# Nine of twelve bias table banks and the second batch's normalised x ahead of the first scores, and one load for the keys' stack

## The edit

Nine table banks stand ahead of the first scores and three at units 1, 2 and 3. Three of the nine reuse banks that earlier ones had, so each waits for an exponential. The shifted bias rows arrive under two semaphores, and a matmul reads only the half of the partitions that its heads lie in. TensorE does banks 0 and 1 ahead of the first turn of queries, and the others around the turns and peels. VectorE computes batch 1's mean and root on their own ahead of the norms of queries and keys, and the moments of all other batches, 24 row tiles, behind them. ScalarE makes batch 1's normalised x and two table banks ahead of the first part of batch 0's queries. The 72 rows of the keys' stack are loaded by one transfer with its rows in another order, where there were three, and the queries' rows are ordered to match.

```diff
@@ -51,7 +51,7 @@
 WEIGHTS_AT = (14, 3)
 FIRST = 24
 EARLY = 40
-TABLE_AT = (0, 1, 2, 3, 6, 7)
+TABLE_AT = (1, 2, 3)
 PADS_AT = 32
 STEPS = 16
 
@@ -245,7 +245,7 @@
         wq_rdy = sem("wq_rdy")
         bias_rows = sem("bias_rows")
         bias_dram = sem("bias_dram")
-        bias_in = sem("bias_in")
+        bias_in = [sem("bias_in0"), sem("bias_in1")]
         flip_rdy = sem("flip_rdy")
         cf_full, cf_rdy = sem("cf_full"), sem("cf_rdy")
         tab_full = sem("tab_full")
@@ -328,8 +328,11 @@
 
 
 
+        assert HX >= 2 * T
         TABS = H * 3 * P // 512
-        TAB_BANKS = [SC[:, k // 2, 512 * (k % 2):512 * (k % 2 + 1)] for k in range(4)] + [M1S[k % 2][:, :] for k in range(TABS - 4)]
+        TAB_BANKS = [SC[:, k // 2, 512 * (k % 2):512 * (k % 2 + 1)] for k in range(4)] + [M1S[k][:, :] for k in range(2)]
+        TAB_BANKS += TAB_BANKS[0:3] + [M1S[k % 2][:, :] for k in range(3)]
+        BANK_READ = (1, 2, 3, 5, 6, 10)
         TABF = arena[:, 8192:8192 + H * 3 * P]
 
         def table_parts(k):
@@ -508,7 +511,7 @@
                 sp.wait_ge(bias_dram, 16)
                 for i in range(4):
                     sp.dma_start(TOE[32 * i:32 * i + 32, :, :],
-                                 bass.AP(toe_d, 4 * i * 3 * P + 1, [[1, 32], [3 * P, 4], [1, TW]])).then_inc(bias_in, 16)
+                                 bass.AP(toe_d, 4 * i * 3 * P + 1, [[1, 32], [3 * P, 4], [1, TW]])).then_inc(bias_in[i // 2], 16)
 
             wrows = [w.rearrange("e i h -> (e i) h").rearrange("(n p) h -> p n h", p=P) for w in (gate_d, up_d)]
 
@@ -542,13 +545,10 @@
                     sp.wait_ge(parts_out[0], 16 * (b + 1))
                     for c in range(3):
                         sp.dma_start(QS[24 * c:24 * c + 24, h0:h0 + n, :],
-                                     bass.AP(parts_d, at + c * P * S, [[H * S, DH], [0, 3], [1, n * S]])
-                                     ).then_inc(done, 16)
+                                     bass.AP(parts_d, at, [[H * S, DH], [P * S, 3], [1, n * S]])).then_inc(done, 16)
                     sp.wait_ge(parts_out[1], 16 * (b + 1))
-                    for c in range(3):
-                        sp.dma_start(KS[24 * c:24 * c + 24, h0:h0 + n, :],
-                                     bass.AP(parts_d, at + 3 * P * S, [[H * S, DH], [P * S, 3], [1, n * S]])
-                                     ).then_inc(done, 16)
+                    sp.dma_start(KS[0:ROWS, h0:h0 + n, :],
+                                 bass.AP(parts_d, at + 3 * P * S, [[H * S, 3 * DH], [0, 3], [1, n * S]])).then_inc(done, 16)
 
                 for half in range(2):
                     if b == NB - 1 and half:
@@ -682,17 +682,26 @@
                                       start=first, stop=False, skip_group_check=True)
                         first = False
 
+            def second_bank(k):
+
+                pe.wait_ge(tab_exp, BANK_READ[k - TABS // 2])
+                table_max(k)
+                for i in range(3):
+                    table_rows(k, i)
+
             def table_rows(k, i):
 
-                if k == 0 and i == 0:
-                    pe.wait_ge(flip_rdy, 1)
-                    pe.wait_ge(bias_in, 64)
+                half = slice(64 * (k // 6), 64 * (k // 6) + 64)
+                if k % 6 == 0 and i == 0:
+                    if k == 0:
+                        pe.wait_ge(flip_rdy, 1)
+                    pe.wait_ge(bias_in[k // 6], 32)
                 parts = table_parts(k)
                 h, c, n, at = parts[i]
                 x = c if c < P else c - P
                 for j in range(4):
-                    mm = pe.matmul(TAB_BANKS[k][32 * j:32 * j + 32, at:at + n], FLIP[:, 32 * (h // 4):32 * (h // 4) + 32],
-                                   TOE[:, h % 4, 96 - 32 * j + x:96 - 32 * j + x + n],
+                    mm = pe.matmul(TAB_BANKS[k][32 * j:32 * j + 32, at:at + n], FLIP[half, 32 * (h // 4):32 * (h // 4) + 32],
+                                   TOE[half, h % 4, 96 - 32 * j + x:96 - 32 * j + x + n],
                                    start=False, stop=i == len(parts) - 1, skip_group_check=True)
                 if i == len(parts) - 1:
                     mm.then_inc(tab_full, 1)
@@ -707,13 +716,13 @@
             def scores(b, n):
                 g, u = divmod(n, UNITS)
                 if b == 0 and n < 2:
-                    pe.wait_ge(tab_exp, 2 * n + 2)
+                    pe.wait_ge(tab_exp, 8 + n)
                 if NU * b + n >= 2:
                     pe.wait_ge(exp_done, NU * b + n - 1)
                 if b == 0 and n == 0:
-                    pe.wait_ge(kq_first, 16 * 6)
+                    pe.wait_ge(kq_first, 16 * 4)
                 elif u == 0 and (g % 2 == 0 or b == 0 and g == 1):
-                    pe.wait_ge(kq_in[g // 2], 16 * 6 * (b + 1))
+                    pe.wait_ge(kq_in[g // 2], 16 * 4 * (b + 1))
                 s = SC[:, n % 2, :]
                 if u < 2:
                     for i in range(2):
@@ -909,34 +918,35 @@
                 pre_qk(0, i)
                 keep_busy(2, OA)
             pre_val(0)
-            keep_busy(9, OA)
             far_bias()
-            pre_turn(0, 0)
-            for k in range(0, 3):
+            for k in range(TABS // 2):
                 table_max(k)
-            peel(0, 0, 0)
-            for k in range(3, 6):
-                table_max(k)
-            peel(0, 0, 1)
-            table_rows(0, 0)
-            table_rows(0, 1)
-            pre_turn(0, 1)
-            table_rows(0, 2)
-            table_rows(1, 0)
-            peel(0, 1, 0)
-            table_rows(1, 1)
-            table_rows(1, 2)
-            peel(0, 1, 1)
-            for k in (2, 3):
+            for k in range(2):
                 for i in range(3):
                     table_rows(k, i)
+            pre_turn(0, 0)
+            table_rows(2, 0)
+            table_rows(2, 1)
+            peel(0, 0, 0)
+            table_rows(2, 2)
+            peel(0, 0, 1)
+            table_rows(3, 0)
+            pre_turn(0, 1)
+            table_rows(3, 1)
+            peel(0, 1, 0)
+            table_rows(3, 2)
+            table_rows(4, 1)
+            peel(0, 1, 1)
+            table_rows(4, 0)
+            table_rows(4, 2)
             pre_xt(1)
             for i in range(3):
-                table_rows(4, i)
+                table_rows(5, i)
+            second_bank(6)
             pre_qk(1, 0)
-            for i in range(3):
-                table_rows(5, i)
+            second_bank(7)
             pre_qk(1, 1)
+            second_bank(8)
             PRE = PE_AT[0]
             for b in range(NB + 2):
                 at = PE_AT[b >= NB]
@@ -945,11 +955,7 @@
                     if b < NB:
                         scores(b, n)
                     if b == 0 and n in TABLE_AT:
-                        k = TABS // 2 + TABLE_AT.index(n)
-                        pe.wait_ge(tab_exp, k - 1)
-                        table_max(k)
-                        for i in range(3):
-                            table_rows(k, i)
+                        second_bank(9 + TABLE_AT.index(n))
                     before = (b, g - 1) if g else (b - 1, GROUPS - 1)
                     if 0 <= before[0] < NB and (b < NB or before[0] == NB - 1 and b == NB and g == 0):
                         if u == 1 and b < NB or n == 0 and b == NB:
@@ -1037,7 +1043,7 @@
 
             def x_seeds(k):
 
-                n0, n1 = (0, T) if k == 0 else (T, NT)
+                n0, n1 = ((0, T), (T, 2 * T), (2 * T, NT))[k]
                 var = NWC[:, 0:2 * (n1 - n0)].rearrange("p (r n) -> p r n", r=2)
                 act.wait_ge(var_rdy, k + 1)
                 act.activation(RSR[:, :, n0:n1], var, ACT.Ln).then_inc(rseed_rdy, 1)
@@ -1053,7 +1059,7 @@
 
             def xar(b):
 
-                act.wait_ge(st_rdy, min(b, 1) + 1)
+                act.wait_ge(st_rdy, min(b, 2) + 1)
                 if b > 0:
                     act.wait_ge(m0_full, USES0 * (b - 1) + 1)
                 norm(XAR, b, 1).then_inc(xar_rdy, 1)
@@ -1124,26 +1130,32 @@
             act.preload_act_table_set("natural_log_exp_and_others")
             x_seeds(0)
             xar(0)
-            for k in range(4):
+            for k in range(2):
+                pre_copy(0, k)
+            x_seeds(1)
+            for k in range(2, 4):
                 pre_copy(0, k)
             root_seeds(0)
             act.wait_ge(cf_full, 1)
             act.activation(CF[:, :], OA[:, 0:H], ACT.Exp).then_inc(cf_rdy, 1)
+            xar(1)
+            for k in range(2):
+                exp_table(k)
             for m in range(2):
                 first_part(0, m)
                 if m == 1:
-                    x_seeds(1)
+                    x_seeds(2)
                 second_part(0, m)
                 third_part(0, m)
-            xar(1)
-            for k in range(3):
+            for k in range(2, 4):
                 exp_table(k)
             pre_copy(1, 0)
-            exp_table(3)
-            exp_table(4)
```

(17 more changed lines are left out.)

## The computation

```python
x1 = layernorm(x)
xn = rms_norm(x1) * ln1_w
q, k, v = xn @ Wq, xn @ Wk, xn @ Wv          # 16 heads of 8
q, k = q * rsqrt(sum(q*q) + eps), k * rsqrt(sum(k*k) + eps)
bias = rel_bias[bucket(key - query)]         # (16, 512, 512), the same for all batches
attn = (q @ k.T + bias) * scale              # masked to keys before the query
y = softmax(attn) @ v
x = x + layernorm(block_output)              # then the experts
```

## Baseline

| what | value |
|---|---|
| time, median of 3 | 589.12 us (588.69 to 589.15) |
| time of the profiled execution | 588.85 us |
| its span in the profile | 587.1 us |
| TensorE matmul busy | 528.2 us, 90% of the span |
| ScalarE busy | 397.0 us, 68% |
| VectorE busy | 379.3 us, 65% |
| GpSimd busy | 352.7 us, 60% |
| first scores start | 38.20 us |
| TensorE busy from 40 to 60 us | 5.00, 4.75, 5.00 and 4.63 of each 5 us |
| granted TensorE clock, 0 to 90 us | 1.00 |

### Profiler output for the unedited kernel

One profiled execution on the slowest core, in us unless ns is written; L12 is line 12 of the kernel. 1 busy time (PEld: TensorE's weight loads), 2 busy tenths in 40 slices (PEclk: granted clock), 3 DMA queues, 4 the chain that ended last, 5 costly groups with the idle time before them and its releaser, 6 DMA issues.

```text
span 587.1 us, 14600 instructions
## 1 busy us (share of the span) xinstructions
PE 528.2 (90%) x4957; PEld 388.6 (66%) x4957; DVE 379.3 (65%) x1087; ACT 397.0 (68%) x884; POOL 352.7 (60%) x453
## 2 busy tenths in 40 slices
PE   6989899999899799999899899999999969999980
PEld 5655456466466456556456566798999969999940
DVE  6824583964984956997956886644775544555347
ACT  3488999888978878887887878364455534555425
POOL 6103646636439895547886546378468888875534
PEclk9999999999999999999999999999989998999996
DMA  8245323213213313213724621212022213321174
GB/s 198 79 135 157 108 81 117 76 54 108 80 39 128 103 52 109 81 60 106 189 90 154 156 65 31 66 41 67 21 60 83 81 54 96 84 78 33 34 291 143
DMA packets 47016, 55.62 MB, mean 95 GB/s; under 512 B 7376, under 2 KB 41056, under 8 KB 44784
## 3 DMA queue, kind: packets, MB, share of 16 engines
q1 hardware_dynamic: 42624, 45.76, 26.8%
q0 software_dynamic: 4320, 8.92, 4.6%
HBM read 36.27 MB, written 18.92 MB: 94 GB/s over the span
## 4 chain that ended last, share of the span: by engine, by line
PE 58%; DVE 15%; POOL 8%; ACT 8%; issue 5%; DMA 4%; DVEq 1%; SPq 0%; ACTq 0%; POOLq 0%
PE SC L865 11%; PE OA L739 9%; PE OA L875 6%; PE M L780 5%; PE M L816 4%; ACT arena L1005 3%; PE SC L721 3%; POOL slots L1744 2%; PE SC L725 2%; PE M L634 2%; POOL ytok L1755 2%; DVE SS L1319 2%; PE SC L731 2%; PE M L653 1%; PE M L846 1%
## 5 line engine op out<-in xcount | busy, mean ns | idle before, releaser
L1005 ACT ACTIVATE arena<-SC 128x1024 f32<-128x1024 f32 x160 | 161.7, 1037 | 13.8 <-PE SC L726 11.9
L865 PE MATMUL SC<-arena 128*128 128x128 f32 (+1 forms) x852 | 109.1, 279 | 0.9 <-DVE arena L1500 0.9
L865 PEld LDWEIGHTS SC<-arena 128*128 128x128 f32 (+1 forms) x852 | 101.6, 187 | 1.4 <-DVE arena L1500 1.1
L1744 POOL DMA_INDIRECT slots<-XBA,IDX x64 | 74.4, 1162 | 37.0 <-DVE IDX L1444 19.6
L739 PE MATMUL OA<-arena 128*32 128x256 f32 (+1 forms) x1536 | 88.9, 349 | 7.1 <-DVE arena L446 3.3
L1492 DVE TENSOR_TENSOR arena<-arena,SC 128x256 f32<-128x256 f32 (+1 forms) x142 | 43.6, 348 | 54.3 <-PE SC L865 47.7
L739 PEld LDWEIGHTS OA<-arena 128*32 128x32 f32 x1536 | 39.2, 109 | 44.7 <-issue 23.2
L445 POOL TENSOR_TENSOR arena<-arena 128x512 f32<-128x512 f32 x32 | 42.8, 1337 | 36.1 <-ACT arena L1005 35.9
L875 PE MATMUL OA<-arena 128*128 (+1 forms) x426 | 60.9, 280 | 2.4 <-DVE arena L1492 1.6
L438 POOL TENSOR_TENSOR arena<-arena 128x512 f32<-128x512 f32 x23 | 31.2, 1357 | 48.5 <-ACT arena L1005 48.5
L875 PEld LDWEIGHTS OA<-arena 128*128 128x128 f32 (+1 forms) x426 | 54.4, 195 | 3.4 <-issue 3.4
(11 more groups left out here) (252 smaller groups left out, 1076.9 us busy)
## 6 DMA issues: line engine op xcount, KB each, us to landing
arena<-parts SPq DMA_DIRECT2D x90, 192.0 KB
parts<-arena SPq DMA_DIRECT2D x16, 384.0 KB, 2.6
arena<-ytok SPq DMA_DIRECT2D x8, 512.0 KB, 6.6
XGA<-slots SPq DMA_DIRECT2D x39, 65.0 KB, 1.9
arena<-slots SPq DMA_DIRECT2D x32, 65.0 KB, 1.8
X<-in_L_attn_x SPq DMA_DIRECT2D x4, 512.0 KB, 5.1
out<-X SPq DMA_DIRECT2D x8, 256.0 KB, 2.5
arena<-parts SPq DMA_DIRECT2D x12, 96.0 KB
```

The lines of the kernel that those rows point to most:

```text
L865: mm = pe.matmul(SC[0:n, r % 2, 512 * m + P * c:512 * m + P * (c + 1)], WSEL[s % 4][:, I * m + i0:I * m + i0 + n], XGT[r % 2], start=True, ...
L1005: act.activation(EB[u], SC[:, n % 2, :], ACT.Exp).then_inc(exp_done, 1)
L1744: pool.indirect_dma_start(out=slots_d.ap(), out_offset=bass.IndirectOffsetOnAxis(ap=IDX[b // 2 % 2][:, k, T * r + t:T * r + t + 1], axis=0 ...
```

## On the chip

Slower: a run takes 1.3% more time than it did.

The kernel became slower: 597.98 us as the median of 10 executions (594.59 to 610.57), against 589.19 us (587.69 to 591.45). The ratio is 1.013, with a 95% interval from 1.0093 to 1.0167. This ratio leaves the longest executions out (the medians alone give 1.015); the profiled one, with 605.97 us, is one of them. Only that one was traced. The others have a time and a mean granted clock, and the two go together: 610.57 us at 0.938, 605.97 us at 0.947, 595.92 us at 0.965, 594.59 us at 0.971, and the kernel before at 0.983. That their loss has the form shown here is inferred from that.

A forecast was written before the change was run, and what follows sets the result against it. The prediction took the start of the first scores and TensorE's work among the first units as the bound. First scores 2.2 us late less 3.2 us gained gave -1.0 us, so 588.1 us, range 586.0 to 590.0 us.

The forecast's parts named there:

- TensorE's work at the durations of before: Ahead of the first scores: maximum term 0.57, shifted rows 0.87, projection 1.13 us; 8.6 us of work from 31.8 us.
- VectorE's norms unchanged: Ahead of the scores: VectorE's added moments, 1.65 + 0.64 us, stand behind the norms; no norm delay was counted.
- Variances late, second part of the keys late by 1.9 us: Ahead of the scores: variances ready at about 30.1 for 27.8 us, keys' second part at 30.75 for 28.84 us.
- First scores 2.2 us late: Start of the first scores: about 40.4 us instead of 38.20 us, behind TensorE's remaining work.
- Three banks fewer among the units give back 3.2 us: Among the first units: three banks are 3.9 us, partly hidden by ScalarE's exponentials, so 3.2 us gained.
- One transfer of the keys lands 1 us sooner: Keys' load ahead of the scores: two issues of 0.65 us dropped, landing about 1 us before 38.06 us.
- The strongest way to the other side: Early part: late variances and crowded TensorE cost 3.5 us, banks return 2 us, 590.6 us; slower by over 0.2%: chance 0.15.

## Review

### Why the prediction was wrong

**The main cause.** In the profiled execution TensorE's clock fell to half at 24.4 us, at the end of an idle stretch of 1.93 us, and stayed at half until 68.8 us, because the shifted rows of the table banks behind the fall use only 64 of the 128 rows. With those matmuls over 128 rows from bank 2 on, and the order and that idle stretch as they were, the clock was back before 29 us and the kernel took 589.24 us, 0.998 of before (0.9959 to 1.0), instead of 1.013 of it. The loss also needs the fall. With both idle stretches of the early part filled by other matmuls and the 64 rows kept, the kernel took 591.54 us, 1.0027 of before (0.9992 to 1.0062); with the waits behind the stretches taken out instead, it took 587.78 us, 0.9956 of before (0.9934 to 0.9978). The 64 rows alone, put into the kernel before, changed nothing that can be measured (ratio 1.0012), and an idle stretch of 2.44 us alone cost 0.27%. Both together in the kernel before cost 0.48%, with the clock back as early as with the idle stretch alone; there the 128-row maximum terms come first behind the fall, which fits, but wasn't tried by itself.

What stays open is what ends a low stretch. It lasted 44.4 us in the changed kernel, 17.1 us with the first idle stretch filled and 13.7 us with GpSimd held back, one execution each. In the last two the clock came back while 64-row matmuls were running; in the first it came back 5.7 us after the last of them had ended at 63.1 us. Over the executions of the changed kernel the mean clock goes from 0.938 to 0.971. The 64 rows delay the return; they don't set its time by themselves.

The Trainium skill ("TensorE: Matmul & The Clock Gate", section "What's actually happening") says that the low clock is the default state and that activity releases it. The falls with idle stretches agree with it. But by the profile TensorE was busy for 44.26 of 44.4 us and the clock was not released: busy time in the profile is not enough for it, and the measurement decides.

**Step by step.**

- *TensorE's work at the durations of before.* This is the step that failed. The prediction took a bank's maximum term, its shifted rows and a projection at 0.57, 0.87 and 1.13 us, and so had the last 8.6 us of TensorE's work end at 40.4 us with the first scores. At half clock they took 1.01, 1.86 and 2.07 us, and the first scores started at 49.58 us. The diff showed both conditions: nine fillers were taken out ahead of a turn that waits for VectorE, and the shifted rows were cut to 64 partitions. The second was passed over as a matter of waits alone. At full clock, too, it costs: a bank's 24 matmuls over 64 rows took 1.00 us, 0.13 us more than over 128.
- *VectorE's norms unchanged.* Failed. The far bias moved forward, so GpSimd's first products met two VectorE operations and stretched them from 0.29 to 1.06 and 1.02 us. With GpSimd held back they took 0.29 us.
- *Variances late, second part of the keys late by 1.9 us.* The mechanism was right: with GpSimd held back the variances were ready at 30.0 us, where 30.1 us was forecast. The wait for them was also the second idle stretch of TensorE (2.16 us with the first one filled, 2.40 us with GpSimd held back), and in both runs the clock fell within it.
- *First scores 2.2 us late.* Mis-sized. With the shifted rows over 128 partitions they start at 41.37 us, 3.2 us late. The missing 1.0 us is less than the 1.4 us by which GpSimd's products delay VectorE; no run parts it from the 3.4 us of low clock that this kernel still has.
- *Three banks fewer among the units give back 3.2 us.* Right, where the clock is up. From the first scores to the matmul of values that waits for GpSimd took 25.6 us before (38.20 to 63.81 us) and 22.5 us with the shifted rows over 128 partitions (41.37 to 63.89 us), 3.1 us less. In the changed kernel as measured, at half clock for most of it, it took 30.8 us.
- *One transfer of the keys lands 1 us sooner.* Wrong in sign. Where it was the last wait it took 5.67 and 5.39 us from its issue, against 4.37 us for the three. With fillers in both idle stretches it landed at 41.80 us, where 39.2 us was forecast. It cost nothing in the changed kernel as measured, since there TensorE was later still.
- *The strongest way to the other side* named the late variances and priced them at 590.6 us. It had one of the two idle stretches, but as lost time and not as the start of a low clock, which costs several times as much.

### What to carry to other kernels

When a change takes fillers out or moves work on TensorE, look for idle stretches at the places where it waits (here those of 1.9 to 2.4 us came with a fall, and some of 1.3 us), and at what runs right behind them: narrow matmuls there turned a fall of 3.4 us into one of 13.7 to 44.4 us. Cutting a matmul's rows saved no time on the engine (a part took 0.85 us over 64 rows and 0.86 us over 128, a whole bank 1.00 us for 0.87) and can keep the clock low, so rows of zeros can be worth keeping. An operation that is moved forward on one engine releases others sooner, and these can meet a third that was alone before.

### What the runs showed of the hardware

A TensorE that the profile counts as busy without a gap can stay at 1.2 GHz: 44.26 of 44.4 us with 64-row table matmuls, projections, scores and turns between them. The same program over 128 rows left 1.2 GHz within 4 us. Falls came with idle stretches of 1.93 to 2.44 us to the releaser: at the end of the stretch or up to 0.7 us behind it in four profiles, and 0.8 and 0.4 us after its start in two. In the 128-row run a later one of 1.55 us was not followed by one, and one of 1.28 to 1.29 us was in two profiles of ten: the length of the stretch alone doesn't decide. One DMA of 288 KB over 72 rows landed later than three of 96 KB issued one after the other (5.67 and 5.39 us against 4.37 us from the first issue), with the source's rows read in another order.
